# Low halves of the message pass: made by GpSimd from a full copy in SBUF, in place of VectorE from PSUM

## The edit

ScalarE evacuates each unit's PSUM bank a second time, with the same function, as a full fp32 copy in SBUF (`far_off`, two buffers). POOL subtracts the upper half from that copy and writes the low half. VectorE's low half of this stage is gone. TensorE may gather into a bank again once the full copy is written (`b_all`), and its sums wait for POOL's signal. The abs stage is only rewritten to share the functions.

```diff
-            def rest_of_distance(u):
+            def rest_of(p, u, k):
                 n = len(buckets(u))
-                pool.wait_ge(g_abs, u + 1)
-                need(pool, b_seg["sage"], u - 2)
+                pool.wait_ge(b_all[p], u + 1)
+                need(pool, b_seg[p], u - 2)
                 pool.sem_inc(passed, 1)
-                pool.tensor_tensor(msg[u % 3][:, 0:n, 3, :], far_off[u % 2][:, 0:n, :], msg[u % 3][:, 0:n, 2, :].bitcast(F32),
-                                   ALU.subtract).then_inc(b_lo["sage"], 1)
+                pool.tensor_tensor(msg[u % 3][:, 0:n, k + 1, :], far_off[u % 2][:, 0:n, :], msg[u % 3][:, 0:n, k, :].bitcast(F32),
+                                   ALU.subtract).then_inc(b_lo[p], 1)
...
             with pool.If(unfitting == 0):
-                pool.sem_inc(passed, 1)
+                for u in range(UNITS):
+                    rest_of("mlp", u, 0)
...
                 for u in range(UNITS):
                     slot_ones_T("mlp", u + 2)
-                    low_half(b_msg["mlp"], b_lo["mlp"], u, ALU.max)
                     slot_ones("mlp", u)
                     for b in ended(u - 2):
                         sums_out("mlp", b)
...
-            def distance(u):
+            def whole(p, u, func):
                 n = len(buckets(u))
-                need(act, b_lo["sage"], u - 1)
-                act.activation(far_off[u % 2][:, 0:n, :], z_bank(u, n).rearrange("p (q f) -> p q f", f=D), ACT.Abs).then_inc(g_abs, 1)
+                need(act, b_lo[p], u - 1)
+                act.activation(far_off[u % 2][:, 0:n, :], z_bank(u, n).rearrange("p (q f) -> p q f", f=D), func).then_inc(b_all[p], 1)
...
             def message_pass():
                 for u in range(UNITS):
                     upper_half(b_z["mlp"], b_msg["mlp"], "mlp", u, 0, ACT.Relu)
+                    whole("mlp", u, ACT.Relu)
                     for b in ended(u - 4):
                         turned_sums("mlp", b)
...
             def both_ends(u):
                 if u < UNITS:
                     pe.wait_ge(b_oht["mlp"], u + 1)
-                    need(pe, b_lo["mlp"], u - 2)
+                    need(pe, b_all["mlp"], u - 2)
                     gather(u, 0, lambda b, s: g_p[:, s, :, :], True, False)
```

More of the change, by code:

```diff
@@ L212, in build @@
             "b_oht", "b_oseg", "b_z", "b_msg", "b_lo", "b_seg", "b_add", "b_turn", "b_out"))
-        g_neg, g_hd, g_lo, g_diff, g_abs = (sem(n) for n in ("g_neg", "g_hd", "g_lo", "g_diff", "g_abs"))
+        g_neg, g_hd, g_lo, g_diff = (sem(n) for n in ("g_neg", "g_hd", "g_lo", "g_diff"))
+        b_all = {p: sem("b_all_" + p) for p in ("sage", "mlp")}
         x_col, x_ea, x_z, x_hot, x_mix, x_msg, x_seg, x_full, x_out, x_tr, x_cnt = (sem(n) for n in (
@@ L714, in _ @@
                 for u in range(UNITS):
-                    rest_of_distance(u)
+                    rest_of("sage", u, 2)
             with pool.Else():
@@ L1475, in distance_pass @@
                     upper_half(g_diff, b_msg["sage"], "sage", u, 2, ACT.Abs)
-                    distance(u)
+                    whole("sage", u, ACT.Abs)
                     for b in ended(u - 4):
@@ L1862, in far @@
                     pe.wait_ge(b_oht["sage"], u + 1)
-                    need(pe, g_abs, u - 2)
+                    need(pe, b_all["sage"], u - 2)
                     gather(u, 1, lambda b, s: g_q[:, s, :, :], True, False).then_inc(b_z["sage"], 1)
```

## The computation

```python
row, col = (edge_index[0], edge_index[1])
m_in = jnp.concatenate([x[row], x[col]], axis=-1)
m = jax.nn.relu(m_in @ w_m1 + b_m1) @ w_m2 + b_m2
agg = jax.ops.segment_sum(m, col, num_segments=x.shape[0])
u_in = jnp.concatenate([x, agg], axis=-1)
h = jax.nn.relu(u_in @ w_u1 + b_u1) @ w_u2 + b_u2
return _layernorm(h, gamma, beta) + x
```

## Baseline

| | |
|---|---|
| median of three runs | 2600.97 us |
| profiled execution | 2600.79 us, span 2599.0 us |
| granted TensorE clock, mean | 0.905 |
| TensorE busy over the span | 78% |
| VectorE busy | 63% |
| ScalarE busy | 34% |
| POOL (GpSimd) busy | 16% |
| message stage, 1768 to 2087 us: TensorE busy | 296.67 of 319 us |
| same stretch: VectorE, ScalarE, POOL busy | 260.95, 93.03, 0.00 us |

### Its profile

How to read it: one execution, slowest core, us unless ns; L and a number is a source line. 1 busy time by engine, 2 the same in 40 slices (tenths; PEclk the granted TensorE clock), 3 DMA queues, 4 the chain that set the end, 5 groups by cost and what they waited for, 6 DMA issues and landing times. The chain is left out here.

```text
span 2599.0 us, 47203 instructions
## 1 busy us (share of the span) xinstructions
PE 2023.0 (78%) x16983; PEld 1393.8 (54%) x16983; DVE 1626.9 (63%) x3335; ACT 894.1 (34%) x1486; POOL 422.7 (16%) x326
## 2 busy tenths in 40 slices
PE   0067599999993999995888888758999973555697
PEld 0044355555541656564777777658999932222254
DVE  3079477676662444455777776557888846999901
ACT  5000255555551111134666666452222233000000
POOL 0034011111100212211555555300000000000000
PEclk6588799999996999997999999879999975998899
DMA  3000011111115666551333333114444401000053
GB/s 110 13 1 0 30 55 70 56 56 69 55 71 129 200 184 204 172 166 41 94 97 98 96 94 97 34 43 132 130 129 129 122 11 66 0 0 0 0 174 118
DMA packets 158924, 217.44 MB, mean 84 GB/s; under 512 B 15624, under 2 KB 111603, under 8 KB 158359
## 3 DMA queue, kind: packets, MB, share of 16 engines
q1 hardware_dynamic: 158744, 214.97, 27.9%
HBM read 179.49 MB, written 35.44 MB: 83 GB/s over the span
## 5 line engine op out<-in xcount | busy, mean ns | idle before, releaser
L1856 PE MATMUL ps<-area 128*128 128x128 bf16 x7500 | 476.0, 220 | 17.1 <-DVE area L1083 17.0
L1856 PEld LDWEIGHTS ps<-area 128*128 128x128 bf16 x7500 | 426.9, 98 | 59.9 <-issue 51.5
L1784 PE MATMUL ps<-area 128*128 128x512 bf16 (+1 forms) x3000 | 415.7, 301 | 53.8 <-DMA area<-a_d 47.9
L1457 ACT ACTIVATE msg<-ps 128x512 fp32r<-128x512 f32 x471 | 277.6, 596 | 288.9 <-PE ps L1856 275.6
L1784 PEld LDWEIGHTS ps<-area 128*128 128x128 bf16 x3000 | 232.8, 98 | 231.8 <-issue 58.9
L1885 PE MATMUL ps<-msg,ohseg 128*128 128x512 f32 (+1 forms) x1250 | 295.0, 357 | 68.7 <-POOL msg L709 43.6
L1094 DVE SCALAR_TENSOR_TENSOR msg<-ps,msg 128x512 fp32r<-128x512 f32 x314 | 214.9, 684 | 180.9 <-ACT msg L1457 180.8
L1703 PE MATMUL ps<-area 128*128 128x385 f32 x900 | 326.9, 503 | 0.0
L933 DVE TENSOR_TENSOR area<-iota_b,slotc 128x640 bf16<-128x640 bf16 x250 | 190.7, 819 | 131.3 <-PE ps L1712 131.1
L1226 DVE TENSOR_SCALAR area<-iota,kw 128x512 bf16<-128x512 f32 (+2 forms) x900 | 266.9, 380 | 5.9 <-PE ps L2006 5.4
L709 POOL TENSOR_TENSOR msg<-area,msg 128x512 fp32r<-128x512 f32 (+1 forms) x157 | 228.4, 1455 | 229.0 <-ACT area L1463 224.1
(11 more groups left out here) (173 smaller groups left out, 1961.2 us busy)
## 6 DMA issues: line engine op xcount, KB each, us to landing
area<-a_d SPq DMA_DIRECT2D x100, 800.0 KB, 4.5
area<-rows_sage SPq DMA_DIRECT2D x156, 256.0 KB, 3.3
area<-rows_mlp SPq DMA_DIRECT2D x156, 256.0 KB, 3.4
a_d<-area SPq DMA_DIRECT2D x25, 800.0 KB, 3.4
e_d<-area SPq DMA_DIRECT2D x25, 192.0 KB, 3.4
tab_a<-area SPq DMA_DIRECT2D x15, 320.0 KB, 2.4
acc<-e_d SPq DMA_DIRECT2D x15, 320.0 KB, 4.9
area<-flat_d SPq DMA_DIRECT2D x150, 9.0 KB
```

The source lines that it names most:

```text
L1457: act.activation(msg[u % 3][:, 0:n, k, :], z_bank(u, n).rearrange("p (q f) -> p q f", f=D), func)\
L1784: last = pe.matmul(ps[:, at_ps + k:at_ps + k + width], parts[:, q * CB + s, part, :], ring[r][:, s, k:k + width], start=(q == 0 and s == 0 ...
L1856: last = pe.matmul(z_bank(u)[:, 128 * j:128 * j + 128], ohT[u % 3][:, j, side_of, :], parts(b, s)[:, part, :], start=(opens and part == 0 ...
```

## Expected

The prediction took TensorE to set the message stage's pace. To 2601 us it added 25.7 us for 24 longer waits at block ends and some 1 us for short last units: 2627 us, range 2614 to 2638.

## Timing with the edit

New time over old: 1.0077, so slower.

The kernel after takes 2621.61 us, the median of three runs (2619.38 to 2621.61), against 2600.97 us before: a ratio of 1.0077, 95% interval 1.0057 to 1.0097, or about 20 us more. The profiled execution has a span of 2619.7 us.

A forecast was written before the change was run, and what follows sets the result against it.

The forecast's parts named there:

- The place and the sign: Message stage, block ends: each of TensorE's 24 waits grows; slower by over 0.2% given 0.91.
- strongest way to the other side: Block ends: waits mostly VectorE's order of work, so 20.8 us vanish, about 2580 us; faster by over 0.2% given 0.04.
- The size of the chain: Block ends: 3.03 us from ScalarE's start to TensorE's instead of 1.96, so 1.07 more per wait, 25.7 us in all.
- The further 1 us for the short last units: End of the message stage: POOL works serially on the short last units, adding some 1 us.
- Between blocks nothing is added: Between blocks: the new chain's 3.0 us fits two periods, 3.8 us; POOL's 1.49 us and hop fit 1.91.
- VectorE's relief buys nothing: Between blocks: freeing VectorE of the low half gains nothing further, since TensorE is already continuous there.
- A POOL cycle longer than TensorE's period: Worse case: POOL above 1.91 us paces all 157 units; at 2.1 us some 30 us more; no separate chance.

## Review

### Why the prediction was right, and which terms were off

**The main cause.** The change made the kernel 20 us slower (2600.97 to 2621.61 us) mainly because the low half now comes at the end of a longer chain at the 24 block ends where TensorE waits. At a block's end ScalarE is stuck in program order on the transpose of the finished sums. When it is free, TensorE already wants the next unit's halves. Before, ScalarE's upper half, VectorE's low half and its one-hots took 1.96 us to TensorE's start; after, ScalarE's upper half and full copy and POOL's subtraction take 2.70 us. TensorE's waits for that chain rose from 21.6 to 40.2 us, 18.6 of the 21.8 us by which the stage grew. Two edits bear this out. With ScalarE's full copy alone put into that chain the kernel before became 12.6 us slower, with no work for POOL. With ScalarE's copy of the transposed sums moved two units later, so that it no longer blocks, the kernel before fell by 26 us to 2575.0 us, and in the kernel after the waits for POOL fell from 40.2 to 0.3 us. (Halving POOL's subtraction also took 14.3 us off these waits and 17 us off the kernel after, but that run relieved VectorE as well.)

**The place and the sign: right.** The prediction put the cost at 24 block ends and named the chain link by link. Its strongest way to the other side, that VectorE's own order of work made the old waits and that they would vanish, did not happen: moving ScalarE's copy alone removed them.

**The size of the chain: too long by 0.33 us.** The forecast summed 3.03 us and so 1.07 us more a block end; the trace has 2.70 us and 0.74 more. It gave the upper half its full 0.6 us before the copy, but back to back ScalarE starts the second one 0.48 us after the first. By the Trainium skill, "ScalarE: Activation LUTs", section "What ACT_TABLE_LOAD costs", consecutive activations overlap by about 0.09 us; the trace has 0.11 (0.59 long, 0.48 apart). And it took 1.49 us for POOL's operation from the abs stage, where at this point of the message stage it took 1.27. The two make 0.34 us.

The 1.49 was not POOL's own time either. In the abs stage, too, POOL took 1.27 us for this operation where VectorE was at a copy from PSUM (23 units, 1.27 to 1.28 us), and 1.49 where a compare in SBUF had begun 0.13 us before it (kernel before; L1083 is the compare, L709 POOL's subtraction):

```profile
1487.04 1.27 POOL L709 TENSOR_TENSOR msg<-area,msg 128x512 fp32r<-128x512 f32 x1 [0.94 <-ACT area L1463]
...
1489.97 0.48 DVE L1083 TENSOR_SCALAR area<-area,iota_p 128x1024 bf16<-128x1024 bf16 x1
```

So the row that the forecast priced already held some of the interference that it left out.

**How the total came so close: in part by luck.** Over 24 block ends 0.33 us are 8 us too much. The further 1 us for the short last units was too much as well: the waits at the stage's end grew only from 2.3 to 2.6 us. Costs that the forecast did not have made up for part of it. TensorE waited 1.0 us for VectorE between blocks. At two block ends POOL's first operation took 1.76 and 1.73 us beside VectorE's, and the waits were 2.06 and 2.32 us instead of 1.57, 1.2 us more together. Behind the wait of 2.06 us the granted clock fell to its lower level, 1.2 GHz, from 1978.90 to 1982.31 us, and two units took 2.36 and 2.99 us instead of 1.88, 1.6 us together. What is left of the 5.4 us between 2627 and the measured 2621.6 is not settled to the last microsecond or two.

**"Between blocks nothing is added": true in this kernel, for a reason that was missed.** The forecast checked POOL's time against TensorE's period and never what POOL does to VectorE. VectorE's one-hots slowed from 479 to 964 ns and from 680 to 942 ns. That costs TensorE only 1.0 us here, because the removed low half (684 ns a unit) had made room and because each wait at a block's end lets VectorE catch up. With ScalarE's copy moved later in both kernels, the waits at block ends and the slack in them are gone: the kernel after took 2605.2 us and the kernel before 2575.0, so the change then costs 30 us, and TensorE's weight loads wait 32.8 us for VectorE. Halving POOL's operation as well brought the kernel after to 2572.9 us. POOL's work alone, read by nobody, took the kernel before with the later copy from 2575.0 to 2643.2 us. So "VectorE's relief buys nothing" was wrong in its reason: the relief paid for POOL's interference. The two costs do not add; each is partly hidden behind the other.

**A POOL cycle longer than TensorE's period: did not happen.** POOL's operation took 1.44 us in the mean, within TensorE's 1.88.

### What to carry to other kernels

When work moves from one engine to another, follow the chain from the point where the pace-setting engine waits, and price its links at the spacing they have back to back. Then price what the new work does to its neighbours: a subtraction on POOL from SBUF can double VectorE's operations that run in SBUF at the same time, and a trace hides this as long as another wait gives VectorE time. Here the wait itself came from the place of one small copy in ScalarE's program order, and moving that copy was worth 26 us in the kernel before, more than the change under study cost.

### What the runs showed of the hardware that was not expected

POOL and VectorE take turns, a whole operation at a time, when both work in SBUF. VectorE's compare of 1024 bf16 values took 0.47 us alone and 1.49 when it began inside a POOL subtraction, ending 0.28 us after it. In the kernel after all 64 such compares of the message stage that began inside a subtraction, from 0.01 to 1.06 us behind its start, ended 0.28 to 0.29 us behind its end, as a wait for that end makes them and a shared bandwidth would not. A POOL subtraction of 1.27 us took 1.86 when VectorE was there first. The order of the starts in a trace does not decide it to the last hundredth: a compare that began 0.03 us before a subtraction took 1.60 us, and the subtraction 1.28. VectorE's operation with one input in PSUM kept its time (677 and 684 ns). By the Trainium skill, "SBUF — State Buffer", section "SBUF: two separate sides", VectorE and GpSimd share one port pair, held as an exclusive lock for a whole instruction by whichever starts first, and VectorE needs it in its 2-port modes or with two inputs in SBUF; the traces agree, with the numbers above.

TensorE's wait rows understate the waits at block ends: the 25 waits of the sums read 21.6 us on the matmuls and 26.0 us on the weight loads, and removing them shortened the stage by 26.9 us. A wait of the matmuls is counted from the end of the last gather in the trace, but in an undisturbed unit the sums start before that end: gathers from 1950.89 for 1.51 us, to 1952.40, and sums at 1952.22, 0.18 us earlier.
